# Node numbers of a window read from PSUM in the edge-to-slot comparison of a two-layer graph kernel

## The edit

A PSUM tile `slots` of 128 x 32 numbers is filled once in each layer with a copy of `window_nodes`; it lies beside `chosen` in the same PSUM bank. The first comparison of every chunk, and in layer 1 that of later windows too, reads its slot numbers from this tile instead of SBUF. In layer 0 the comparisons of later windows go on reading and writing SBUF. TensorE waits for the copy once, ahead of its first weights of layer 0.

```diff
--- before.py
+++ after.py
@@ -393,8 +393,11 @@
             hid_bank = psum("hid_bank", [2 * HID, 512])
             w_banks = psum("w_banks", [P, 4, 512])
             chosen = w_banks[:, 2, 512 - CH * WIN:].rearrange("p (k n) -> p k n", n=WIN)
+            slots, late_slots = w_banks[:, 2, 512 - (CH + 1) * WIN:512 - CH * WIN], keep["window_nodes"][:]
         else:
-            chosen = psum("chosen", [P, 512])[:, 0:CH * WIN].rearrange("p (k n) -> p k n", n=WIN)
+            chosen_bank = psum("chosen", [P, 512])
+            chosen = chosen_bank[:, 0:CH * WIN].rearrange("p (k n) -> p k n", n=WIN)
+            slots = late_slots = chosen_bank[:, CH * WIN:(CH + 1) * WIN]
             late_chosen = chosen
             names = sb("fetched_names", [P, FETCHES + 2])
             row_parts = sb("row_parts", [P, NT, 3, D], BF16)
@@ -415,6 +418,7 @@
         w_used = sem("w_used")
         chunk_summed = sem("chunk_summed")
         spread_ready = sem("spread_ready")
+        slots_made = sem("slots_made")
         more_spread = sem("more_spread")
         window_ready = sem("window_ready")
         window_added = sem("window_added")
@@ -722,6 +726,7 @@
                 pe.wait_ge(part_copied, 3 * NG)
             if weighted:
                 make_hidden(0, 0, 0)
+                pe.wait_ge(slots_made, 1)
                 make_weights(0)
                 make_hidden(1, 0, 1)
 
@@ -908,6 +913,7 @@
         def _(dve):
             passes = dve.alloc_register(f"dve_passes{layer}")
             dve.reg_mov(passes, 0)
+            nc.vector.tensor_copy(slots, keep["window_nodes"][:]).then_inc(slots_made, 1)
 
             def weigh(c, i, h):
 
@@ -932,12 +938,12 @@
                     if b < NB - 1:
                         last.then_inc(w_used, 1)
 
-            def make_spread(c, h, first, place):
+            def make_spread(c, h, first, place, numbers):
 
                 dve.drain()
                 nc.vector.scalar_tensor_tensor(
                     place, keep["dst"][:, bass.ds(c * CH, CH)].unsqueeze(2).broadcast_to([P, CH, WIN]), first,
-                    keep["window_nodes"][:].unsqueeze(1).broadcast_to([P, CH, WIN]), ALU.subtract, ALU.is_equal)
+                    numbers.unsqueeze(1).broadcast_to([P, CH, WIN]), ALU.subtract, ALU.is_equal)
                 dve.drain()
                 return nc.vector.tensor_tensor(
                     spread[:, h % 2, :, :].rearrange("p k (n d) -> p k n d", d=NY),
@@ -947,7 +953,7 @@
 
             def first_spread(c, h):
 
-                made = make_spread(c, h, keep["first_node"][:, bass.ds(c, 1)], chosen)
+                made = make_spread(c, h, keep["first_node"][:, bass.ds(c, 1)], chosen, slots)
                 made.then_inc(w_used if weighted else spread_ready, 1)
 
             def add_window(n):
@@ -974,7 +980,7 @@
                         dve.drain()
                         nc.vector.tensor_scalar(base[:], base[:], float(WIN), None, ALU.add)
                         dve.drain()
-                        make_spread(c, h, base[:], late_chosen[:]).then_inc(more_spread, 1)
+                        make_spread(c, h, base[:], late_chosen[:], late_slots).then_inc(more_spread, 1)
                         add_window(n)
                 dve.sem_inc(chunk_summed, 1)
```

## The program it belongs to

```python
# layer 0
h = silu(edge_scalars @ fcW1 / sqrt(8))
w = h @ fcW2 / sqrt(64)                       # 192 weights for each edge
xs, xv = f_s[src], f_v[src]                   # gathered rows, 64 + 3 * 32
outA = wA * xs * y0
outD = wD * einsum('eud,ed->eu', xv, y1) * INV3
outB = wB[:, :, None] * xs[:, :, None] * y1[:, None, :]
outC = wC[:, :, None] * xv * y0[:, :, None]
agg = segment_sum(concat(outA, outD, outB, outC), dst)
x = layernorm(x + cos * sc + sin * (agg @ W2))
# layer 1
m = messages of s[src], v[src], y             # linear maps and a cross product
x = layernorm(x + x + relu(linear(segment_sum(m, dst))))
```

## Baseline

| | |
|---|---|
| time, median of 3 runs | 3951.76 us (3949.53 to 3954.45) |
| profiled execution | 3951.15 us, its span 3949.3 us, mean granted TensorE clock 0.939 |
| busy in 100 to 1900 us (layer 0) | TensorE 1644.07, VectorE 1106.17, GpSimd 1367.43 us of 1800; clock 0.91 |
| busy in 2150 to 3900 us (layer 1) | TensorE 1683.86, VectorE 1211.38, GpSimd 1327.24 us of 1750; clock 1.00 |
| slot comparison, L938 | 224 in each layer, 459 ns median, 128x224 float32 |
| product with the harmonics, L942 | 225 and 224, mean 1092 ns, 128x896 float32 |

### Its profile

How to read it: one execution, slowest core, us unless ns; L and a number is a source line. 1 busy time by engine, 2 the same in 40 slices (tenths; PEclk the granted TensorE clock), 3 DMA queues, 4 the chain that set the end, 5 groups by cost and what they waited for, 6 DMA issues and landing times. The chain is left out here.

```text
span 3949.3 us, 74752 instructions
## 1 busy us (share of the span) xinstructions
PE 3616.8 (92%) x17882; PEld 2352.9 (60%) x17883; DVE 2537.1 (64%) x4748; ACT 608.5 (15%) x1826; POOL 2898.2 (73%) x3029
## 2 busy tenths in 40 slices
PE   6999998999999999998977999999999999999997
PEld 4556555555565655565555666666666666666665
DVE  4666666666666666666647776666666666666665
ACT  2122122121221221221123000000000000000000
POOL 3777777777777777777746777777777777777775
PEclk8989899898988998899987999999999999999998
DMA  8454443433443343443424433333333333333333
GB/s 273 142 145 140 128 107 103 108 101 104 107 107 103 100 107 103 107 103 101 108 73 109 102 97 93 97 94 97 97 93 98 94 96 97 95 97 97 93 98 82
DMA packets 335518, 424.26 MB, mean 107 GB/s; under 512 B 68896, under 2 KB 255088, under 8 KB 335216
## 3 DMA queue, kind: packets, MB, share of 16 engines
q0 software_dynamic: 145376, 249.86, 26.9%
q1 hardware_dynamic: 169696, 139.72, 11.4%
q10 hardware_dynamic: 20400, 34.23, 2.6%
HBM read 338.58 MB, written 84.95 MB: 107 GB/s over the span
## 5 line engine op out<-in xcount | busy, mean ns | idle before, releaser
L539 POOL DMA_INDIRECT gathered<-src_table,edge_src x1563 | 1503.4, 962 | 504.3 <-issue 475.2
L539 POOL DMA_INDIRECT gathered<-x_table,edge_src x1451 | 1387.8, 956 | 499.8 <-issue 441.3
L653 PE MATMUL window<-product,spread 128*128 128x320 f32 x3150 | 1061.6, 496 | 4.7 <-DVE spread L942 4.5
L653 PEld LDWEIGHTS window<-product,spread 128*128 128x128 f32 x3150 | 667.9, 218 | 471.8 <-issue 290.2
L920 DVE TENSOR_TENSOR product<-w_banks,gathered 128x256 f32<-128x256 f32 (+1 forms) x896 | 341.6, 381 | 644.6 <-DMA gathered<-src_table,edge_src 618.6
L713 PE MATMUL fetch_bank_even<-row_parts,match 128*128 128x480 bf16 x2695 | 564.0, 366 | 0.3
L713 PE MATMUL fetch_bank_odd<-row_parts,match 128*128 128x480 bf16 x2695 | 563.7, 366 | 0.0
L635 PE MATMUL w_banks<-fc,hidden 64*128 64x192 f32 x3136 | 398.7, 351 | 167.2 <-DVE spread L942 160.9
L653 PE MATMUL window<-gathered,spread 128*128 128x160 f32 x2924 | 450.3, 305 | 88.3 <-DMA gathered<-x_table,edge_src 49.8
L653 PEld LDWEIGHTS window<-gathered,spread 128*128 128x128 f32 x2924 | 415.4, 192 | 153.5 <-issue 127.9
L925 DVE TENSOR_TENSOR product<-w_banks,gathered 128x192 f32<-128x192 f32 x1568 | 487.0, 345 | 0.0
(11 more groups left out here) (139 smaller groups left out, 2014.9 us busy)
## 6 DMA issues: line engine op xcount, KB each, us to landing
slab<-total SPq DMA_DIRECT2D x452, 80.0 KB
total<-slab SPq DMA_DIRECT2D x450, 80.0 KB
sums<-total SPq DMA_DIRECT2D x98, 320.0 KB, 4.0
gathered<-src_table,edge_src POOLq DMA_INDIRECT x1563
gathered<-x_table,edge_src POOLq DMA_INDIRECT x1451
total<-zeros ACTq DMA_DIRECT2D x55, 320.0 KB, 3.3
total<-zeros SPq DMA_DIRECT2D x45, 320.0 KB
radial<-in_radial ACTq DMA_DIRECT2D x224, 32.0 KB
```

The lines of the kernel that those rows point to most:

```text
L539: pool.indirect_dma_start(place, None, table, bass.IndirectOffsetOnAxis(keep["src"][0:rows, t:t + 1], axis=0),).then_inc(rows_in[h], 16)
L653: mm = pe.matmul(window[:, 0:width], spread[:, h % 2, k, :], row, start=(k == 0), stop=row is rows[-1][1])
```

## Forecast, written ahead of the run

The prediction took GpSimd's gathers to bound both layers. Gains of 20 us in layer 0 and 7 us in layer 1, 27 us, were cut to 25 us: 3951.8 - 25 = 3927 us, range 3912 to 3949.

## Measured

New time over old: 0.991, so faster.

The changed kernel takes 3916.62 us (3916.14 to 3918.95) against 3953.11 us before, each the median of four runs: 36.5 us less, a ratio of 0.991 with a 95% interval of 0.9893 to 0.9927. It is faster by 0.9%. The profiled executions differ by 3949.3 - 3917.1 = 32.2 us of span.

A forecast was written before the change was run, and what follows sets the result against it.

The forecast's parts named there:

- That GpSimd's gathers bound both layers, hardly ever waiting for another engine: Both layers: GpSimd sets the pace; 475.2 of 504.3 us idle in layer 0 and 441.3 of 499.8 in layer 1 is issue.
- Layer 0: 0.09 us for each of 224 comparisons, 20 us, since the comparison follows the last gather's landing at a steady phase: Layer 0's gathers: the comparison meets the next ones at a steady phase, so 0.09 us x 224 = 20 us is gained.
- Layer 1: half of the excess, 7 us of 14.5: Layer 1's gathers: the comparison drifts, so about half of the 14.5 us by which mean exceeds median goes, 7 us.
- A little left with the SBUF operand that remains, 2 us off: Comparison's remaining SBUF operand, both layers: a little stretching stays, so 25 us of the 27 us is gained.
- The way to a slower kernel: the comparison gets slower by 0.1 us, as it reads and writes one PSUM bank: Comparison, with TensorE busy nearly all of layer 1: window sums held back in each chunk, about 3962 us; slower has chance 0.06.
- The sign: Whole kernel: faster, chance 0.78, against 0.16 for within 0.2% and 0.06 for slower.
- the path: GpSimd's gathers, both layers: less stretching shortens the kernel, as GpSimd sets the pace; 39.5 us of stretching in all.
- the mechanism: Slot comparison reading two SBUF tensors contends for SBUF access while a gather begins; one gather took 1.04 us instead of 0.95.

## Afterwards

### Why the prediction was right, and where its sizes were off

The main cause: VectorE's slot comparison read two tensors from SBUF, and a gather of GpSimd that began 0.1 us or more after it, while it ran, waited for its end: 280 gathers did, and lost 38 us in all. GpSimd sets the pace of both layers, so these waits were the kernel's time. With one of the two operands in PSUM they are gone: the gathers' busy time fell by 32.5 us, and the span of the profiled execution by 32.2 us. The median of the runs fell by 36.5 us, from 3953.11 to 3916.62 (ratio 0.9893 to 0.9927).

- *That GpSimd's gathers bound both layers, hardly ever waiting for another engine.* Right. Their idle time stayed at 504 to 506 and 499 to 500 us while their busy time fell, and the span followed one for one. With 119 us more VectorE work in layer 0, which moved the comparison of the kernel before to a later moment, the time still fell (by 27.0 us), so VectorE was not in the way.
- *Layer 0: 0.09 us for each of 224 comparisons, 20 us, since the comparison follows the last gather's landing at a steady phase.* The steady phase is right: 196 of the 224 ended 0.1 to 0.4 us after a gather's start. The price was a little low, and that the total is so near is partly luck: the waits were 25.0 us, or 0.11 us for each comparison, and the 3.8 us by which the other gathers became longer made 21.3 us of them.
- *Layer 1: half of the excess, 7 us of 14.5.* This term was sized too low: the gathers' busy time fell by 11.2 us, and the comparison's own share was 13.0 us, most of the excess and not half. The comparison does not drift evenly there; 93 of 224 ended 0.1 to 0.4 us after a gather's start, where an even spread over the 1.25 us from gather to gather would put 224 x 0.3 / 1.25, or 54. Another 1.9 us went because other operations, nearly all of them a row's normalisation, no longer met the start of a gather, and the other gathers took back 3.6 us: 13.0 + 1.9 - 3.6 = 11.3 us.
- *A little left with the SBUF operand that remains, 2 us off.* Wrong. With one SBUF input in the comparison the gathers take 0.94 to 0.95 us in the mean at every offset of it, and none was stretched by it.
- *The way to a slower kernel: the comparison gets slower by 0.1 us, as it reads and writes one PSUM bank.* It took 455 ns instead of 459, and the slower way did not come.

The sum was 25 us of gain, where the trace has 32.2 and the runs 36.5. The sign, the path and the mechanism were right; layer 1's term, the price in layer 0 and the deduction made it too small. The profiled execution after took 2.3 us more than its median (3918.95 us), and the one before lay 2.0 us under its median, which together is the 4.3 us between the two figures.

### What to carry to other kernels

Where GpSimd's gathers set the pace, compare their mean with their median: the difference times the count is about what stretches them in all (39.5 us here), and the timeline at the stretched ones names what does. Look for an operation that ends a fixed time before each long gather ends. Give each VectorE operation of two tensors that runs beside them at most one from SBUF; either operand may be the one in PSUM, even at the price of a small copy for each chunk (0.16 us here). That is not enough for every operation: the row's normalisation below has one SBUF tensor as input and stretches gathers too. Where that can't be had, the offset matters: the same operation, begun after the gather has read its numbers, cost nothing.

### What had not been expected

- The wait is not of the whole gather: it reads about 0.14 us after its start (0.95 us, less the 0.81 us that it needs behind the operation it waited for). A comparison with two SBUF inputs that began behind a gather's start, while it ran, neither stretched it nor was stretched: 138 of them, all ended before the next gather read, took 462 ns at most.
- The wait goes either way. A comparison that began 0.09 us or less ahead of a gather did not stretch it but took up to 521 ns itself and ended 0.43 us after the gather's start. For the product of 1.09 us, made to read two SBUF tensors, the limit lay between 0.046 and 0.037 us ahead. So each seems to take what the two share only some 0.2 us after its recorded start (an estimate: 0.14 + 0.09 and 0.14 + 0.04).
- Other operations stretched gathers before as well. In layer 1, 42 gathers of 0.98 us or more had no comparison over their start. Each ends 0.81 to 0.83 us after a VectorE operation that was running at its start, as those behind a comparison do: 39 after a row's normalisation, 2 after the sum ahead of it and one, of 2.0 us, after a difference of 1.3 us, the last two kinds with two SBUF tensors as inputs. The normalisation has one, and two numbers for each partition beside it, and writes to SBUF (start and duration in us, kernel before):

```profile
2757.04 0.36 DVE L1019 TENSOR_SCALAR rows<-rows,norm  x1
...
2757.23 0.99 POOL L539 DMA_INDIRECT gathered<-x_table,edge_src  x1 [0.30 <-issue]
```

- The 39 lost 1.9 us together. After the change 1 of the 49 normalisations stretches a gather; the others begin less than 0.15 us ahead of one or behind its start. The change left the operation as it was and only moved it, so this part of the gain is luck. The normalisation also waits in a way that no comparison does: 7 that began 0.41 to 0.53 us into a gather took 0.48 to 0.60 us instead of 0.36 and ended 1.01 us after its start. Which of its operands does either was not tried.
- A change in layer 0's timing alone moved layer 1's gathers from a mean of 956 to 951 ns by shifting offsets, 8.5 us of busy time (1387.8 to 1379.3; 1386.9 in the run of the copy in SBUF, on the same chip): 48 long gathers under a comparison there instead of 87, and 1 behind a normalisation instead of 39. A few microseconds of any variant of this kernel are such luck.
